# A two-layer recurrent block: sum stage, front and FFN end in a new order, the front's last quantisation product on GpSimd, two-operand forms in the norms

**Profile.** The page is one execution under the profiler, slowest core; times in us unless marked ns, Lnnn a source line. Parts: engine busy times, 40 slices in busy tenths (PEclk is TensorE's granted clock), DMA queues, the critical chain, the costliest instruction groups (busy, mean ns, idle before and its releaser), DMA issues.

```text
span 3748.8 us, 47372 instructions; the slowest of 8 cores (3727.0 to 3748.8 us)
## 1 busy us (share of the span) xinstructions
PE 2817.5 (75%) x14270; PEld 1338.7 (36%) x14270; DVE 2164.2 (58%) x3220; ACT 1887.8 (50%) x2549; POOL 277.1 (7%) x480
## 2 busy tenths in 40 slices
PE   3266555457344447999999999969989999788886
PEld 2133323223111113444444444434434444333332
DVE  6699979863222223777777777843433344354434
ACT  5477666654122221344444444431047777688885
POOL 0000000100000000000000000012211111000000
PEclk9977777777666668999999999979999999899999
DMA  6332444332422222022222222264333332388764
GB/s 197 114 122 97 146 151 135 129 126 92 168 98 85 70 71 111 27 69 69 69 70 69 69 70 69 74 206 114 94 88 94 79 79 76 81 208 208 177 157 148
DMA packets 255676, 410.17 MB, mean 109 GB/s; under 512 B 158012, under 2 KB 160060, under 8 KB 254022
## 3 DMA queue, kind: packets, MB, share of 16 engines
q1 hardware_dynamic: 210630, 253.49, 23.9%
q0 software_dynamic: 42688, 145.26, 10.8%
q10 hardware_dynamic: 2112, 8.39, 0.7%
HBM read 261.71 MB, written 145.23 MB: 109 GB/s over the span
## 4 chain that ended last, share of the span: by engine, by line
PE 55%; issue 16%; ACT 12%; DVE 9%; DMA 6%; POOL 0%; ACTq 0%; DVEq 0%; SPq 0%; POOLq 0%
PE ps_u L1259 7%; PE ps_o L1266 7%; PE ps_s L1281 6%; PE ps_s L1627 6%; PE ps_s L1114 5%; PE ps_u L1459 5%; PE ps_u L1471 5%; PE ps_o L1641 5%; ACT mem L1652 3%; DMA s_tm<-mem 3%; DVE mem L379 2%; PE ps_u L1736 2%; PE ps_u L921 2%; PE ps_s L474 2%; ACT mem L504 1%
## 5 line engine op out<-in xcount | busy, mean ns | idle before, releaser
L1652 ACT ACTIVATE mem<-ps_s 128x1024 bf16<-128x1024 f32 (+2 forms) x640 | 548.6, 894 | 199.9 <-PE ps_s L1627 192.4
L1627 PE MATMUL ps_s<-mem 65*128 65x512 bf16 (+3 forms) x1280 | 351.3, 356 | 79.9 <-ACT mem L1652 73.7
L474 PE MATMUL ps_s<-identb_sb,mem 128*128 128x128 bf16 x2016 | 184.2, 249 | 289.2 <-ACT mem L504 114.4
L1641 PE MATMUL ps_o<-mem 128*128 128x512 bf16 (+3 forms) x1280 | 350.9, 356 | 27.4 <-DVE mem L1659 26.2
L1114 PE MATMUL ps_s<-mem 128*128 128x512 bf16 x512 | 197.4, 570 | 205.3 <-ACT mem L1124 205.3
L1281 PE MATMUL ps_s<-mem 128*128 128x512 bf16 x1408 | 341.2, 385 | 0.0
L1259 PE MATMUL ps_u<-mem 128*128 128x512 bf16 (+1 forms) x1536 | 337.8, 363 | 4.4 <-DMA mem<-xqT 4.4
L1266 PE MATMUL ps_o<-mem 128*128 128x512 bf16 (+1 forms) x1536 | 336.4, 362 | 0.0
L1354 ACT ACTIVATE mem<-ps_u 128x512 f32<-128x512 f32 x192 | 107.8, 562 | 380.4 <-PE ps_u L1259 238.7
L474 PEld LDWEIGHTS ps_s<-identb_sb,mem 128*128 128x128 bf16 x2016 | 153.0, 112 | 341.5 <-issue 321.3
L1150 DVE TENSOR_TENSOR mem<-mem,ps_s 128x1024 f32<-128x1024 f32 x32 | 39.1, 1222 | 403.1 <-PE ps_s L1114 403.1
(11 more groups left out here) (183 smaller groups left out, 4092.4 us busy)
## 6 DMA issues: line engine op xcount, KB each, us to landing
mem<-x_in SPq DMA_DIRECT2D x64, 512.0 KB, 4.0
mem<-x_in SPq DMA_DIRECT2D x16, 1024.0 KB, 5.2
s_tm<-mem POOLq DMA_DIRECT2D x32, 512.0 KB, 2.9
mem<-s_tm SPq DMA_DIRECT2D x32, 512.0 KB, 5.4
x<-mem POOLq DMA_DIRECT2D x32, 512.0 KB, 7.1
g<-mem POOLq DMA_DIRECT2D x32, 512.0 KB, 3.0
mem<-x SPq DMA_DIRECT2D x32, 512.0 KB, 6.1
out<-mem POOLq DMA_DIRECT2D x32, 512.0 KB, 5.3
```

The source lines that it names most:

```text
L474: mm = e.transpose(ps[:, 128 * b:128 * b + 128], x[:, 128 * b:128 * b + 128], identb)
L1627: mm = e.matmul(ps_s[t % 2][:, off:off + w], kt[z][:, 128 * jb:128 * jb + 128], qt[z][:, q0:q0 + w], start=True, stop=True)
L1641: mm = e.matmul(ps_o[m4 % 2][:, q0 - 512 * q4:q0 - 512 * q4 + w], vt[z][:, 128 * jb:128 * jb + 128], PT[t % 3][:, off:off + w], start=(jb ...
L1652: e.activation(PT[t % 3][:, 0:tot], ps_s[t % 2][:, 0:tot], AF.Exp, scale=0.125).then_inc(h_E, 1)
```

**Old kernel.**

| | before |
|---|---|
| time, median of 3 runs | 3749.44 us (3749.0 to 3751.2) |
| the profiled execution: its time, and the span of its slowest core | 3750.31 us, 3748.8 us |
| spans of the 8 cores | 3727.0 to 3748.8 us |
| busy over the span: PE, DVE, ACT, POOL | 75%, 58%, 50%, 7% |

**Reference program.**

```python
def fp4_quant_dequant(x):
    xb = x.reshape(shape[:-1] + (shape[-1] // 16, 16))
    scale = jnp.maximum(jnp.max(jnp.abs(xb), -1, keepdims=True) / 6.0, 1e-12)
    idx = jnp.searchsorted(_MID, jnp.abs(xb / scale))
    return (_GRID[idx] * jnp.sign(xb) * scale).reshape(shape)

# layer 0
xn = layernorm(x)
s = attention0(xn)          # scores are 64 x 64 per head, summed over all tokens;
                            # residual: (xn * 0.5 + out * 0.5) / sqrt(0.5)
h = silu(fp4(xn) @ fp4(w_gate).T) * (fp4(xn) @ fp4(w_up).T)
x = x + s * silu(fp4(h) @ fp4(w_down).T)
# layer 1
xn = layernorm(x)
s = causal_attention(xn @ Wq.T + bq, xn @ Wk.T + bk, xn @ Wv.T + bv) @ Wo.T + bo
x = x + s * silu(xn @ sign(weight).T)
```

**Modification.**

- Sum stage: ScalarE's list per tile was normalisation of j, residual of j, transposed copy of j - 1; it becomes normalisation of j + 1, copy of j, residual of j. The w_down chunks 0 and 1 are quantised ahead of the loop, and each of the others in pieces of four instructions per tile over five tiles; their transposes follow six tiles after a chunk's first piece.
- Front: step 8 of all 76 quantisation jobs of the front goes from VectorE to GpSimd, with four scale buffers (`bm`) instead of two and a semaphore `q_r` from VectorE to GpSimd. In ScalarE's list the sums of the next tiles come before the normalisation, and two of the four casts of a step move to its end. The zeroing of the attention matrix and the two scalings move ahead of the last step.
- Norms: `scalar_tensor_tensor` with a constant becomes `tensor_tensor`; the constant goes into a `tensor_scalar` ahead of it.
- FFN end: the last two tiles of layer 1's norm get buffers of their own, their transposes come behind the 2nd and the 4th unit of the projections, VectorE takes the first two units within the FFN's loop, three of layer 1's weight loads are issued after the FFN's last loads, and the memsets of ones for the attention go to GpSimd.

```diff
 def q_step(e, s, n, job):
         if s == 0:
-            if n >= 2:
-                e.wait_ge(q_o, n - 1)
+            if 2 <= n < Q_D:
+                e.wait_ge(q_r, n - 1)
+            if 4 <= n < Q_D:
+                e.wait_ge(q_o, n - 3)
+            if n >= Q_D:
+                e.wait_ge(q_o, max(n - 1, Q_D))
...
         elif s == 7:
-            e.tensor_tensor(o, o, t["m"], ALU.subtract).then_inc(*vs.up())
+            sb = e.tensor_tensor(o, o, t["m"], ALU.subtract)
+            if n < Q_D:
+                sb.then_inc(q_r, 1)
+            else:
+                sb.then_inc(*vs.up())
         else:
             e.tensor_tensor(grp(o, 16), grp(o, 16), rep(t["bm"], nb, 16), ALU.mult).then_inc(q_o, 1)
+    def q_out_pool(e, n, o, bm):
+        e.wait_ge(q_r, n + 1)
+        e.tensor_tensor(grp(o, 16), grp(o, 16), rep(bm, o.shape[1] // 16, 16), ALU.mult).then_inc(q_o, 1)
...
+    Q_D = 2 * (len(QS) + len(QX))
...
-        for s in range(9):
+        for s in range(8 if i < 22 else 9):
             for h, job in enumerate(jobs):
+                if not a <= 2 * s + h < b:
+                    continue
...
 def ln_var_dve(e, p):
-        e.tensor_scalar(ln_s[:, cs], ln_s[:, cs], 1.0 / D, None, ALU.mult).then_inc(*vs.up())
+        e.tensor_scalar(ln_s[:, cs], ln_s[:, cs], -1.0 / D, None, ALU.mult).then_inc(*vs.up())
...
-        e.scalar_tensor_tensor(ln_nb[:, cs], ln_s[:, cs], -1.0, ln_r[:, cs], ALU.mult,
-                               ALU.mult).then_inc(ln_rs, 1)
+        e.tensor_tensor(ln_nb[:, cs], ln_s[:, cs], ln_r[:, cs], ALU.mult).then_inc(ln_rs, 1)
...
 def p0_dve(e):
+            if k == NP:
+                sm_first_dve(e)
...
-                x_quant_dve(e, k, 0 if k in SIDE_AT else 4, 9)
+                x_quant_dve(e, k, 0 if k in SIDE_AT else 4, 8)
...
 def p0_act(e):
-            cv_out_act(e, k)
+            if k < NP:
+                cv_out_act(e, k, 0, 2)
+            cv_sum_act(e, k + 1)
+            if k + 2 < NP:
+                ln_sum_act(e, k + 2)
             if k + 1 < NP:
                 ln_xn_act(e, k + 1)
...
-            cv_sum_act(e, k + 1)
-            if k + 2 < NP:
-                ln_sum_act(e, k + 2)
+            cv_out_act(e, k, 2 if k < NP else 0, 4)
...
 def p0_pool(e):
         for i in range(7):
-            side_pool(e, i)
+            side_out_pool(e, i)
+            if i >= 1:
+                side_pool(e, i - 1)
+        side_pool(e, 6)
         for k in STEPS0:
+            if k in SIDE_AT:
+                side_out_pool(e, SIDE_AT[k])
...
-            cv_pool(e, k)
+            cv_pool(e, k, 0, 2)
+            if 0 <= k < NP:
+                for h in range(2):
+                    n = QX[k] + h
+                    q_out_pool(e, n, p0_xqb[:, D * h:D * h + D], wg_t[n % 4]["bm"])
             if k in SIDE_AT:
                 side_pool(e, SIDE_AT[k])
+            cv_pool(e, k, 2, 4)
...
+    D_PER, D_LAG = 4, 6
+    D_FIRST = {c: 5 * (c - 2) for c in range(2, EC)}
...
+    def a_xb_act(e, j):
+        if j >= NT:
+            return
+        e.wait_ge(a_xin[j % 2], slot(j))
+        if j >= 2:
+            e.wait_ge(a_tr, j - 1)
+        e.activation(a_xb[j % 2], a_x[j % 2], AF.Identity, bias=ln_nb[:, j:j + 1],
+                     scale=ln_r[:, j:j + 1]).then_inc(a_xbd, 1)
+
     def a_act(e):
         e.wait_ge(ln_sc, 2)
+        a_xb_act(e, 0)
         for j in range(NT):
-            e.wait_ge(a_xin[j % 2], slot(j))
-            if j >= 2:
-                e.wait_ge(a_tr, j - 1)
-            e.activation(a_xb[j % 2], a_x[j % 2], AF.Identity, bias=ln_nb[:, j:j + 1],
-                         scale=ln_r[:, j:j + 1]).then_inc(a_xbd, 1)
+            a_xb_act(e, j + 1)
+            for c in d_at(j):
+                d_tr_act(e, c)
+            a_xT_act(e, j)
             if j >= 2:
                 e.wait_ge(a_st[j % 2], slot(j - 2))
             e.activation(a_so[j % 2], a_x[j % 2], AF.Identity, bias=ln_nb2[:, j:j + 1],
                          scale=ln_r2[:, j:j + 1]).then_inc(a_t, 1)
-            for c in d_at(j - 1):
-                d_tr_act(e, c)
-            if j >= 1:
-                a_xT_act(e, j - 1)
-        a_xT_act(e, NT - 1)
 
     def a_dve(e):
+        side_dve(e, 22)
+        side_dve(e, 23)
         for j in range(NT):
-            for c in d_at(j):
-                side_dve(e, 22 + c)
+            for c, a, b in d_steps(j):
+                side_dve(e, 22 + c, a, b)
...
 def f_sp(e):
-            if j == NT + 1:
-                for k in range(1, 4):
-                    l1w_sp(e, k)
...
 def f_dve(e):
+                if j == NT + DLAG and si == 2:
+                    u_dve(e, 0, 0, False)
                 if si == 2:
                     n_var_dve(e, j - DLAG - 1)
+                if j == NT + DLAG and si == 2:
+                    u_dve(e, 0, 1, False)
...
-    def aug_dve(e):
+    def aug_pool(e):
...
 sync block:
         f_sp(e)
+        for k in range(1, 4):
+            l1w_sp(e, k)
...
 vector block:
-        aug_dve(e)
-        for C, u in FIRST_UNITS:
+        for C, u in FIRST_UNITS[2:]:
             proj_dve(e, C, u, False)
...
 tensor block:
-        for C, u in FIRST_UNITS:
+        for i, (C, u) in enumerate(FIRST_UNITS):
             u_pe(e, C, u)
+            if i in (1, 3):
+                ft_pe(e, ("n", NT - 2 + i // 2, 0))
```

More of the change, by code:

```diff
@@ L250, in q_tmp @@
                     rs=side_b[:, 176 + 88 * h:176 + 88 * h + cols // 16])
-    wg_t, wd_t = [q_tmp(h, D) for h in range(2)], [q_tmp(h, HB) for h in range(2)]
+    wd_t = [q_tmp(h, HB) for h in range(2)]
+    q_bm = side_o[:, 5 * D:5 * D + D // 2].bitcast(F32)
+    wg_t = [dict(q_tmp(z % 2, D), bm=q_bm[:, 64 * z:64 * z + 64]) for z in range(4)]
     m = Take(mem, rest)
@@ L304, in build @@
     cv_st = sem2("cv_st")
+    q_r = sem("q_r")
     q_w, q_o = sem("q_w"), sem("q_o")
@@ L415, in side_sp, with side_dve @@
             e.dma_start(out=x, in_=src).then_inc(w4_in[k % 4], 16)
-    def side_dve(e, i):
+    def side_dve(e, i, a=0, b=18):
         chunks = SIDES[i]
-        jobs = [(c[2], c[2], c[3], wg_t[h]) for h, c in enumerate(chunks)]
+        jobs = [(c[2], c[2], c[3], wg_t[(QS[i] + h) % 4]) for h, c in enumerate(chunks)]
         if i >= 22:
@@ L508, in side_tr, with side_out_pool @@
         f(e, "w", 2 * i + 1)
+    def side_out_pool(e, i):
+        for h, c in enumerate(SIDES[i]):
+            q_out_pool(e, QS[i] + h, c[3], wg_t[(QS[i] + h) % 4]["bm"])
     def side_pool(e, i):
@@ L675, in cv_fac_dve, with cv_out_act @@
         factor_dve(e, slice(18 + 2 * k, 20 + 2 * k), cv_fac)
-    def cv_out_act(e, k):
+    def cv_out_act(e, k, a, b):
         if k < 7:
             e.wait_ge(cv_fac, k + 2)
-        for n in cv_of(k):
+        for n in cv_of(k)[a:b]:
             if n < 8:
@@ L695, in cv_out_act, with cv_pool @@
                          AF.Sign if (n - 16) // 8 == 3 else AF.Copy).then_inc(cv_w, 1)
-    def cv_pool(e, k):
-        for n in cv_of(k):
+    def cv_pool(e, k, a, b):
+        for n in cv_of(k)[a:b]:
             if n < 16:
@@ L766, in x_quant_dve @@
                 xv = p0_x2[p % 3][:, D * h:D * h + D]
-                q_step(e, s, QX[p] + h, (xv, xv, p0_xqb[:, D * h:D * h + D], wg_t[h]))
+                q_step(e, s, QX[p] + h, (xv, xv, p0_xqb[:, D * h:D * h + D], wg_t[(QX[p] + h) % 4]))
     def qk_evac_act(e, j):
@@ L806, in q_hat_dve @@
             e.wait_ge(p0_hat, j)
-        e.tensor_scalar(ss, ss, 0.125, EPS_MP, ALU.mult, ALU.add).then_inc(*vs.up())
+        e.tensor_scalar(ss, ss, 0.125 * math.sqrt(SQS), EPS_MP * math.sqrt(SQS), ALU.mult,
+                        ALU.add).then_inc(*vs.up())
         e.wait_ge(*vs.at())
-        e.scalar_tensor_tensor(p0_rr, ss[:, 0:NH], SQS, ss[:, NH:2 * NH], ALU.mult,
-                               ALU.mult).then_inc(*vs.up())
+        e.tensor_tensor(p0_rr, ss[:, 0:NH], ss[:, NH:2 * NH], ALU.mult).then_inc(*vs.up())
         e.wait_ge(*vs.at())
@@ L1000, in sm_act, with sm_first_dve @@
         e.activation(sm_sc, sm_sc, AF.Exp).then_inc(sm_exp, 1)
-    def sm_dve(e):
+    def sm_first_dve(e):
         e.wait_ge(q_o, QX[NP - 1] + 2)
@@ L1007, in sm_dve @@
             e.tensor_scalar(a, b, RS2, None, ALU.mult).then_inc(ln_sc, 1)
+    def sm_dve(e):
         e.wait_ge(sm_ev, 8)
@@ L1071, in a_sp @@
         side_sp(e, 23)
-        for c, j in D_AT[0:3]:
-            side_sp(e, 24 + c)
+        side_sp(e, 24)
+        side_sp(e, 25)
         for j in range(2, NT):
-            for c, j0 in D_AT[3:6]:
-                if j == j0 + 3:
-                    side_sp(e, 24 + c)
             a_load_sp(e, j)
+            for c, j0 in D_FIRST.items():
+                if c >= 4 and j == D_FIRST[c - 2] + 9:
+                    side_sp(e, 22 + c)
             if j in (4, 8):
@@ L1084, in a_sp, with d_steps @@
                 e.dma_start(out=(w_g, w_u)[i], in_=(wgT_d, wuT_d)[i]).then_inc(wT_in[i], 16)
-    D_AT = ((0, 0), (1, 0), (2, 0), (3, 5), (4, 10), (5, 15), (6, 20), (7, 25))
+    D_PER, D_LAG = 4, 6
```

(61 more changed lines are left out.)

**Estimate beforehand.** Between 917 and 1447 us no engine is full; each tile's serial chain bounds the stage. Gains in sum stage, front and FFN end: 3749 - 205 - 20 - 28 = 3496 us; predicted 3495 us, from 3425 to 3575 us.

**Effect.** New time over old: 0.9324, so faster.

| | before | after |
|---|---|---|
| time, median | 3750.04 us (3749.0 to 3751.2) | 3495.72 us (3493.0 to 3501.9) |
| ratio | | 0.9324, 95% interval 0.9308 to 0.934 |
| the profiled execution: its time, span of its slowest core | 3750.31 us, 3748.8 us | 3501.92 us, 3500.4 us |

A forecast was written before the change was run, and what follows sets the result against it.

The forecast's parts named there:

- The mechanism in the sum stage: Sum stage: ScalarE's residual waits for the store two tiles back, ahead of the needed transposed copy; a tile takes 13.6 us serially.
- once in three tiles: Sum stage: with the new order the store is waited for only once in three tiles.
- summed to 8.0 us: Sum stage, per tile: residual 1.24, load 4.0 with about 0.5 around it, normalisation 1.23, copy 1.00: 8.0 us.
- 205 us forecast: Sum stage's first matmul to the FFN's: 530 us falls to 325 us, a gain of about 205 us.
- The eight stops for w_down: Sum stage: quantisation in pieces saves eight stops of about 17 us, counted as already in the 205 us.
- its 60 us for loads and ends: Sum stage: besides 32 tiles at 8.3 us, some 40 us for two FFN weight loads and 20 us at the ends.
- the low granted clock: Sum stage: at about 0.6 clock TensorE needs 6.4 + 0.6 us per tile, so it would fit in 8.0 us.
- The front's 20 us: Front: gain of 20 us in all, from +30 to -70 us, from fewer VectorE products and casts without mid-step store waits.
- VectorE's four products less per step: Front: VectorE loses 4 products of 1.22 us a step; GpSimd takes them and may hold VectorE up.
- The other part of the front's forecast, the casts: Front: ScalarE's casts no longer wait in mid-step for a store (9.0 us); part of the 20 us gain.
- 28 us forecast: FFN's end: last tile's loads wait 17 us behind weights, then memsets 6.5 us; TensorE idles 27 of 60 us; gain about 28.
- The way to no gain: Front: GpSimd's product takes 4.8 us and stops VectorE throughout; 76 products add 272 us, kernel 3788 us; slower 0.03.

**Why the prediction was right, and which of its terms were not.**

The kernel went from 3750.0 to 3495.7 us (ratio 0.9324, interval 0.9308 to 0.934), and the main cause is the sum stage: between the front and the FFN 240 of the 254 us were won (624.6 us before, 384.4 us after, mean of three cores). Of these, 153 us come from ScalarE's new order alone: with only that order put back, the kernel took 3652.4 us and the stretch 537.1 us. The other 88 us come from cutting the quantisation of w_down in pieces: with only the chunks whole again, the kernel took 3583.3 us and the stretch 472.9 us.

- **The mechanism in the sum stage was read rightly.** The prediction said that ScalarE's residual waits for the store of the tile two back, and that the transposed copy which the matmuls need stands behind it, so that everything of a tile runs in series. Before the change ScalarE waited 319 us in the stage for that store, after it 6 us, and 320 us again with the old order. The prediction expected the store to be waited for still once in three tiles; it was twice in the whole stage. A tile fell from 13.6 us to 7.8 us (medians of the stage), where the loop of residual, load, normalisation and copy had been summed to 8.0 us.
- **Its size was too small: 205 us forecast, 229 measured** for the same stretch, from the sum stage's first matmul to the FFN's (527.1 to 297.7 us). Plain tiles took 7.8 and not 8.3 us. The eight stops for w_down, 17 us each, that the prediction counted inside its 205 us had no room there: 32 tiles of 13.6 us and its 60 us for loads and ends leave 35 of the 530 us for them. Cutting the quantisation in pieces was worth 88 us all the same. Another 11 us were won ahead of the sum stage (97.5 to 86.8 us from stage m's first matmul), which the prediction did not count; with three chunks of w_down quantised ahead again instead of two it was 94.0 us. That the low granted clock would leave TensorE just enough time was said too carefully: between 1000 and 1100 us, with TensorE busy 61 instead of 35 us, the granted clock was 0.86 instead of 0.62 of full speed, and 16 matmuls took 3.6 us in many tiles (the 2.4 GHz level) instead of 6.4 (the 1.2 GHz level).
- **The front's 20 us did not come: 816.8 us before, 818.9 after.** The step that failed is that VectorE's four products less per step are a gain. GpSimd needs 2.08 us for one instead of 1.22 us, what follows waits for it, and while it runs, small VectorE operations behind it stand still: three of them, which take 183, 175 and 161 ns by themselves, took 625, 1200 and 1533 ns on average, 69 us more in all. So VectorE was not relieved: its busy time, which counts this standing still, was 596 us from 100 us to the front's end, and 595 us with the products back on it. With the product back on VectorE the front took 790.3 us and the kernel 3478.0 us.
- **The other part of the front's forecast, the casts, held.** The prediction saw that ScalarE's casts would no longer wait in mid-step for a store: they waited 63 us for stores in the front before, and 6 us after. From the seventh normalisation to the last, the steps with most of these casts, the front took 373 us before and 334 us after, with GpSimd's products in it (slowest core of each).
- **A second loss in the front was not foreseen.** The sums of squares of w_v and w_o, now ahead of the normalisation, wait there for a load that SP issues late (9.9 us in the step at 232 us), and the seventh normalisation started 49 us later than before (423.9 and 374.8 us; with these sums alone back at the step's end 372.9 us). In that run the front took 776.9 us, 42 us less. This loss belongs to ScalarE's new order more than to GpSimd: with the product back on VectorE, ScalarE still waited 65 us for these loads (71 us after, slowest core of each). Each of the two changes undone gives back time; they were not undone together. If they added up, the rest of the front's new order would be worth 29 + 42 - 2 = 69 us, an estimate by subtraction.
- **The FFN's end was oversized: 28 us forecast, 14.5 us from the FFN to the end of the kernel, of which 5 before the attention's start** (1310.0 us before, 1305.5 after, from the FFN's first matmul to ScalarE's first instruction of the attention). The load of 17 us and VectorE's memsets left the chain, and the first projection starts 24 us earlier (1046.9 to 1023.3 us behind the FFN's first matmul). The step that failed is that all of TensorE's idle time there was counted as gain: a store of x of 8.9 us is on the chain now, and GpSimd's four memsets of 1.8 us stand in front of the store of the first unit, for which VectorE waits 14.7 us. With these memsets moved behind all stores, the projections to v began 8 us earlier and the attention's start waited 12 us longer. The other 10 us lie later, and 9 of them at the change between the two sequences: between the 320th and the 340th of the attention's 640 exponentials. There VectorE's second set of memsets (four of 1.76 us), beside which TensorE was busy 7.7 of 20 us, is gone. That these memsets are the cause is read from the traces and was not tried by itself.
- **The way to no gain** that the prediction named, GpSimd holding VectorE up for the whole of a slow product, exists, but the whole move costs 29 us and not 272: the product takes 2.08 us and not 4.8, which no run shows, and only the few operations that follow at once are held.
- **The norms' forms** do nothing: with the three-operand forms back the same operations took 1200 and 1532 ns, the kernel 3497.9 us.

So the mechanism of the sum stage was foreseen, but that the sum came out within 1 us is luck, because three errors cancelled: +35 us between the front and the FFN, -22 us in the front, -13.5 us behind the FFN's start.

**What to carry to other kernels.**

When a stage shows no full engine and a period far above every engine's work, follow the chain through one tile, and look in the in-order list of each engine for an instruction that waits for a late event (a store) ahead of one that the next tile needs; here swapping them was worth 153 us of 3750. The same reading tells what a reorder can break: every instruction that is moved forward brings its own wait with it, so check when its load is issued before putting it in front of something critical. Work moved to an idle engine is not free if that engine's next instruction is a store that others wait for, or if, as here, the next operations of the engine that was to be relieved stand still while it runs.

**What the runs showed of the hardware.**

While GpSimd ran a tensor_tensor on 128 x 1024 bf16 elements (2.08 us), some of VectorE's operations, on as little as 128 x 2 elements, were held until it ended: a tensor_scalar on 128 x 32 took 1.94 us and the next, a tensor_tensor on 128 x 16, 1.77 us, beside two products in a row (first VectorE's timeline, then GpSimd's, kernel after):

```profile
582.41 1.94 DVE L831 TENSOR_SCALAR front_small<-front_small 128x32 f32<-128x32 f32 x1
584.45 1.77 DVE L834 TENSOR_TENSOR front_small<-front_small 128x16 f32<-128x16 f32 x1
```

```profile
582.04 4.16 POOL L397 TENSOR_TENSOR mem<-mem 128x1024 bf16<-128x1024 bf16 x2 [12.45 <-DVE mem L386]
```

It was not expected that a tensor_scalar with a single tile as input would wait too. Not every operation does: a reciprocal on 128 x 2 that began while a product ran took 0.16 us, as it does alone, and the tensor_tensor right behind it 1.63 us (VectorE, then GpSimd):

```profile
449.41 0.16 DVE L765 RECIPROCAL ln_r<-ln_q 128x2 f32<-128x2 f32 x1
449.67 1.63 DVE L767 TENSOR_TENSOR ln_nb<-ln_s,ln_r 128x2 f32<-128x2 f32 x1
```

```profile
449.04 4.13 POOL L397 TENSOR_TENSOR mem<-mem 128x1024 bf16<-128x1024 bf16 x2 [17.82 <-DVE mem L386]
```

In the front after 100 us, 15 such reciprocals began within a product and none took over 0.16 us; the 15 tensor_tensor behind them took 1.62 us on average, and the one that began outside 0.16 us. Five tensor_reduce from 128 x 1024 to 128 x 64 that began within a product took 1.21 us, as elsewhere.

The Trainium skill, SBUF — State Buffer, section "Who interferes with whom", states that VectorE and GpSimd share a pair of ports under an exclusive lock, which VectorE needs for two SBUF inputs or for its 2-port modes, open to tensor_scalar; the waits here and their absence with the product on VectorE agree with it. The GPSIMD Engine Reference of the Trainium skill, section "Elementwise — side-by-side cycle accounting", gives 1.96 times VectorE's time for a float32 addition of 2048 columns; here it was 2080 / 1220 = 1.7 times for a product of 1024 columns of bf16 with a broadcast float32 factor.

A memset of bf16 on a single partition (1 x 2048, 1.80 us on GpSimd, 1.76 us on VectorE) took as long as on 128 (1.82 and 1.76 us).
